# The last group's shared maxima moved between the weights of the first attention block

**Profiler page.** How to read it: one execution, slowest core, us unless ns; L and a number is a source line. 1 busy time by engine, 2 the same in 40 slices (tenths; PEclk the granted TensorE clock), 3 DMA queues, 4 the chain that set the end, 5 groups by cost and what they waited for, 6 DMA issues and landing times.

```text
span 759.0 us, 21382 instructions
## 1 busy us (share of the span) xinstructions
PE 643.8 (85%) x8679; PEld 580.8 (77%) x8679; DVE 617.6 (81%) x1878; ACT 439.1 (58%) x527; POOL 329.2 (43%) x343
## 2 busy tenths in 40 slices
PE   0689898888988988898898888597989989998992
PEld 0468777767867776777777777597989989998992
DVE  5966688988989989979989899998559759759764
ACT  4888898878889989979889892632120020002001
POOL 5006567576576675676666666610022004005000
PEclk9999999999999999999999999799999999999996
DMA  9865748739648567549575555700050051000001
GB/s 321 268 237 195 250 152 336 264 112 336 241 158 324 206 213 287 193 154 348 202 263 216 211 179 186 261 12 1 1 222 28 2 219 31 1 1 29 1 1 30
DMA packets 35607, 127.07 MB, mean 167 GB/s; under 512 B 6144, under 2 KB 18688, under 8 KB 31408
## 3 DMA queue, kind: packets, MB, share of 16 engines
q1 hardware_dynamic: 23328, 105.52, 37.3%
q0 software_dynamic: 9056, 18.56, 8.1%
q10 hardware_dynamic: 3120, 1.57, 0.7%
HBM read 104.60 MB, written 21.04 MB: 166 GB/s over the span
## 4 chain that ended last, share of the span: by engine, by line
PE 51%; DVE 30%; ACT 15%; issue 3%; DMA 1%; DVEq 0%; ACTq 0%
PE psB L851 14%; PE psA L851 13%; PE psB L736 9%; DVE acc L982 7%; ACT arena L472 6%; DVE row_max L1140 4%; DVE weights L1305 4%; PE psA L705 4%; PE psA L695 4%; ACT arena L485 3%; ACT arena L479 3%; PE psB L719 3%; PE psB L724 2%; DVE acc L1121 2%; DVE acc L979 2%
## 5 line engine op out<-in xcount | busy, mean ns | idle before, releaser
L424 POOL DMA_INDIRECT G<-h_rows,idx x256 | 261.8, 1023 | 181.1 <-issue 107.7
L736 PE MATMUL psB<-h,arena 128*128 128x128 bf16 x3072 | 217.4, 222 | 32.3 <-DVE acc L982 31.3
L736 PEld LDWEIGHTS psB<-h,arena 128*128 128x128 fp8e4 x3072 | 184.1, 99 | 68.7 <-DVE acc L982 48.6
L1305 DVE SCALAR_TENSOR_TENSOR weights<-r_all,lam,arena 128x1024 f32<-128x1024 f32 x128 | 176.7, 1407 | 41.1 <-PE psA L851 21.5
L982 DVE TENSOR_TENSOR acc<-acc,psB 128x512 f32<-128x512 f32 x224 | 152.5, 681 | 56.4 <-PE psB L736 54.8
L485 ACT ACTIVATE arena<-psA 128x1024 fp8e4<-128x1024 f32 x128 | 131.2, 1025 | 49.0 <-PE psA L705 48.9
L479 ACT ACTIVATE arena<-psA 128x1024 fp8e4<-128x1024 bf16 x128 | 129.7, 1025 | 12.6 <-PE psA L695 11.4
L851 PE MATMUL psA<-Whg,weights 128*128 128x129 f32 x1024 | 124.7, 286 | 11.6 <-DVE weights L1305 11.6
L851 PEld LDWEIGHTS psA<-Whg,weights 128*128 128x128 f32 x1024 | 123.2, 202 | 13.5 <-issue 13.1
L851 PE MATMUL psB<-Whg,weights 128*128 128x129 f32 x1024 | 118.4, 280 | 5.5 <-DVE weights L1305 5.5
L851 PEld LDWEIGHTS psB<-Whg,weights 128*128 128x128 f32 x1024 | 117.9, 196 | 6.0 <-issue 5.5
(11 more groups left out here) (160 smaller groups left out, 595.9 us busy)
## 6 DMA issues: line engine op xcount, KB each, us to landing
arena<-in_adj SPq DMA_DIRECT2D x32, 2048.0 KB
maskT_rows<-arena SPq DMA_DIRECT2D x32, 512.0 KB
arena<-maskT_rows SPq DMA_DIRECT2D x4, 4096.0 KB, 14.6
G<-h_rows,idx POOLq DMA_INDIRECT x256
x_sb<-in_x SPq DMA_DIRECT2D x4, 512.0 KB, 6.3
h_rows<-r_all ACTq DMA_DIRECT2D x3, 512.0 KB, 8.3
out<-h SPq DMA_DIRECT2D x3, 512.0 KB, 3.2
h_rows<-r_all SPq DMA_DIRECT2D x1, 512.0 KB, 3.8
```

The lines of the kernel that those rows point to most:

```text
L424: pool.indirect_dma_start(own_rows[:, b, k, :], None, h_ext, bass.IndirectOffsetOnAxis(ap=idx[:, b, k:k + 1], axis=0), bounds_check=N + P ...
L736: last = pe.matmul(p_G[c % 2][:, s * P:(s + 1) * P], first[:, t % 2, j, :], h3[:, j, part, :], start=part == 0, stop=part == 2)
L1305: V.scalar_tensor_tensor(weights[:, n % WB, :].rearrange("p (i r) -> p i r", i=SB), r_all[:, SP_ROWS * s:SP_ROWS * (s + 1)].rearrange("p ( ...
```

**Timings so far.**

| what | value |
|---|---|
| median of three runs | 759.5 us |
| profiled execution, its time | 760.74 us |
| its span | 759.0 us |
| TensorE matmul busy | 643.8 us (85%) |
| VectorE busy | 617.6 us (81%) |
| ScalarE busy | 439.1 us (58%) |
| GpSimd busy | 329.2 us (43%) |
| chain that ended last, by engine | PE 51%, DVE 30%, ACT 15% |

**Reference program.**

```python
def masked_max(h, adj):              # over each node's neighbours
    m = max over j with adj[i, j] != 0 of h[j]
    return m if i has a neighbour else 0

h = relu(layernorm(x))               # x: 4096 x 128, adj: 4096 x 4096, 0/1, density 1/256
x = x + masked_max(h, adj)
h = relu(layernorm(x))
Wh = h @ W                           # 128 x 128
e = leaky_relu(Wh @ a[:128] + (Wh @ a[128:]).T, 0.2)
att = softmax(where(adj > 0, e, -9e15), axis=1)
x = x + elu(att @ Wh)
```

**Patch.** The shared maxima of the last group were eight calls in a row ahead of the weights of step 12, followed by `finish_group` and `scale`. Now one call stands ahead of each of the weights 10 to 17, `finish_group` ahead of 18 and `scale` ahead of 20. The last tile's own rows are merged ahead of step 7, not 9. On TensorE the group's four products stand ahead of steps 22, 24, 25 and 26, not 18 to 21. No operation is added or left out.

```diff
@@ tensor engine, first block
-                if j == 18:
+                if j == 22:
                     turn_h2(NG - 1)
-                if j == 19:
+                if j == 24:
                     make_s(NG - 1)
-                if j == 20:
+                if j == 25:
                     make_t(NG - 1)
-                if j == 21:
+                if j == 26:
                     make_Wh(NG - 1)
@@ vector engine, first block
-                if j == 9:
+                if j == 7:
                     last_own(T - 1)
-                if j == 12:
-                    for k in range(SHARED):
-                        share(NG - 1, k)
+                if 10 <= j < 10 + SHARED:
+                    share(NG - 1, j - 10)
+                if j == 10 + SHARED:
                     finish_group(NG - 1)
+                if j == 12 + SHARED:
                     scale(NG - 1)
```

**Predicted.** TensorE was taken to set the first attention block's pace; removing 4.22 us idle and 1.8 us of clock loss wins 6.0 us, less a remaining wait of 0 to 0.3. Forecast 753.8 us, between 752.8 and 755.8 in 8 of 10 cases.

**Effect.** Run time went down by 0.72%.

The kernel after takes 754.03 us, the median of 13 runs (751.34 to 758.9), against 759.5 us (757.67 to 762.16, 13 runs). The ratio is 0.9928, 95% interval 0.9909 to 0.9947: 5.5 us less.

The account below looks back on a forecast made before the run.

Parts of the forecast that it names:

- The two terms: First attention block, TensorE ahead of step 12 and behind: 4.22 us idle plus 1.8 us of lowered clock, 6.0 us removable.
- the clock's term: Six TensorE steps after the idle time took 12.60 us against 10.8 at 1.80 each, granted clock 0.92: 1.8 us removable.
- The race: First block, step 18: VectorE's weights ready between 523.6 and 524.6 us, TensorE wanting them at 524.4; wait left 0 to 0.3.
- The products: Steps 22 to 26: operands ready some 4 us before; steps between the last product and step 28 cover its copy as before.
- The strongest way to the other side: Shares wait on rows not landed, or later products hold step 28: some 8 us lost, 762 us; slower given 0.02.

**Why the prediction was right, with one new wait it did not see.**

**The cause.** In the first attention block TensorE sets the pace: it uses one tile of weights a step, 1.80 us each, and VectorE, which makes the tiles, runs at most four steps ahead of it. In the kernel before VectorE did the last group's shared maxima and the finishing and scaling behind them in one run, and its next weights began 11.35 us after that run had begun (505.02 to 516.37 us). TensorE ran out of weights and stood idle for 4.22 us, and then ran six steps in 12.60 us that take 10.96 at full clock. The change spreads VectorE's work between weights, and the idle time and the slow steps are both gone: from the block's third step to the second block TensorE needed 64.17 us, not 70.19. That is 6.0 us, and the medians differ by 5.5 (759.5 and 754.03 us, ratio 0.9928, 0.9909 to 0.9947).

**The two terms.** The prediction took 4.22 us for the wait and 1.8 us for the clock behind it. The wait was right, and the clock's term a little large: six steps at full clock took 10.96 us, not the 10.8 of six times 1.80, so the clock cost 1.64. The two together are 5.86 of the stage's 6.02 us. With the wait left in place but filled with 36 records of matmuls of the same shape, the six steps behind it took 10.96 us at a granted clock of 1.00, and the stage was 1.58 us shorter: that is the clock's term by itself. With the finishing and the scaling alone taken out of VectorE's run and the products moved, the wait was 1.27 us, the clock stayed at 1.00 and the stage took 65.61 us.

Before the change, 4.22 us without a matmul were followed by a stretch at a mean granted clock of 0.86, a mixture of its two levels: 0.50 (1.2 GHz) from 519.00 to 521.00 us and 1.00 (2.4 GHz) from 522.00 on. The row has the stretch, TensorE's busy time, the granted clock and what the DMA moved:

```profile
517.80:530.30 12.50, 12.50 (x97) 0.86 0.00 1
```

The Trainium skill, in "TensorE: Matmul & The Clock Gate", Part 1, says that "the default state is throttled, and activity releases the throttle". The filled wait agrees: the same steps behind activity ran at 1.00.

**The race.** The prediction had the weights of step 18 ready between 523.6 and 524.6 us in the time of the kernel before, against a demand at 524.4, and left a wait of 0 to 0.3 us. They were ready at 521.14 in the trace after, which ran 2.1 us earlier (its third step began at 488.80, not 490.90), so at 523.2 in the old time, 0.4 us earlier than the early end of the estimate. The eight pairs of a share and a tile of weights took 2.25 us each, where 18.5 us for the eight, 2.31 each, had been taken; the finishing took 2.11 us (517.75 to 519.86), where 2.3 had been taken. There was no wait.

**The products.** The prediction said that the copy of the last product would be covered by the steps ahead of step 28, as before. For TensorE that held, but not "as before": VectorE now stood idle for 6.11 us ahead of the weights of step 28, the last 4.9 of them for that copy alone. The kernel before did not have this wait, as seven steps lay between the last product and step 28, and now two do. The weights were ready 0.9 us before TensorE's step 28. Of this group they read only `lam`, which ScalarE had written by 537.2 us; the semaphore that VectorE waits on counts the later copy of Wh as well. The step that failed is that one: the later place was checked against TensorE's need of the copy and not against VectorE's. It cost nothing here, by a narrow margin.

**Both halves have a part in the gain.** With VectorE's half alone TensorE waited 2.13 us for the normalised rows ahead of the transposes of step 18, and the kernel took 756.75 us, where the kernel before took 760.32 beside it; the stage was 3.67 us shorter than before and 2.35 longer than with both. With TensorE's half alone the 4.22 us stayed, and the kernel took 759.21 us, which the runs cannot tell from the kernel before.

**The strongest way to the other side**, new waits for rows not yet landed or at step 28, did not happen: the shares followed the weights ahead of them without idle time, from 499.38 us on. The prediction leaned on a stretch that began at 517.70 us and found no DMA in it, but the shares read their rows before that. The stretch that bears on them, in the kernel before, has next to no DMA either (the last three numbers are the granted clock, the DMA engines' busy share and GB/s):

```profile
498.00:517.70 19.70, 15.58 (x134) 14.91 (x133) 19.07 (x54) 8.90 (x17) 0.00 (x0) 1.00 0.00 1
```

In the trace after, the gathered rows moved until about 496.3 us, 3 us ahead of the first share.

**What to carry to other kernels.**

Where one engine feeds another through a few buffers, compare each run of other work on the feeder, and the making of the next tile behind it, with the time that the lead lasts. Here TensorE had work for 8.56 us from the start of VectorE's run (505.02 to 513.58): the tiles ahead of it, and another group's products between them. The run of 11.35 us and the next tile, 1.28, are 12.6, and TensorE stood idle for 4.22; with the run cut to 8.40 us (504.84 to 513.24) they are 9.7, and it stood idle for 1.27. Each wait is within 0.2 us of what those sums exceed the 8.56 us by. A quarter of the run moved elsewhere, together with the later products, gave 4.6 of 6.0 us; cutting the run into pieces, with the last tile's own rows merged earlier, gave the rest. When work on the feeder moves back, move what consumes its result too, and check every engine that waits for that result, not only the one that sets the pace.

**What the runs showed of the hardware.**

How much a wait of TensorE costs in clock did not follow from its length. In this block the waits of 1.27 and 2.13 us were followed by steps at full clock (18.10 us for ten steps; 1.95 us for the next one), in one execution each. The wait of 4.22 us was followed by a fall in both executions that had it, and the fall did not cost the same: 12.60 us for six steps in the kernel before, and 20.40 us for ten in the kernel with only the products moved, which is 1.6 and 2.3 us over the 10.96 and 18.10 us that six and ten steps took at full clock. In the first the clock was still at 1.00 in the wait and fell as the steps began; in the second it was at 0.56 already in the last 2.3 us of the wait. A wait of one length thus cost 5.9 us in one execution and 6.5 us in another.

Nor is a shorter wait safe. TensorE also stands idle for 2.6 us ahead of each later block, three times in each of the six traced executions. After nine of these eighteen waits the granted clock fell to about 0.50, and after the other nine it stayed at 1.00: it fell after all three in the kernels before and after, so these waits do not touch their comparison, and after none in the kernels with one half of the change alone. The first row is from the kernel before, seven steps where 12.8 us would do at full clock; the second is from the kernel with VectorE's half alone, six steps in the usual 10.96:

```profile
622.74 14.38 PE L851 MATMUL psA<-Whg,weights 128*128 128x129 f32 x112 [2.60 <-DVE weights L1305]
```

```profile
621.33 10.96 PE L851 MATMUL psA<-Whg,weights 128*128 128x129 f32 x96 [2.60 <-DVE weights L1305]
```

What decides between the two stays open here. So the waits of 1.27 and 2.13 us may cost clock in another execution.

The profiled executions also reached the first block's third step at different times, 488.80 to 494.21 us, though the kernels have the same operations up to there. That is as large as the effect, and only the stage measured from its own start shows it cleanly.
